# First attention of a two-layer cross-attention kernel: products of two quads of heads put side by side, four PSUM banks dealt out anew

## The diff under test

Five things change together. On TensorE `values(b, 0)` moves from behind `rows(nxt, 1)` to behind `turn(b, 8)`, and `values(b, 1)` from ahead of `turn(b, 8)` to behind it, so that the two stand side by side ahead of `score(b, 5)`. ScalarE's `values_out` of both move accordingly. The banks of the entries from w0 to q12 are dealt out anew. ScalarE's `fill_hi(far, 0)` moves ahead of `turned(b, 0)`. VectorE's `fill_lo(far, 0)` moves ahead of `key_lo(nxt, 1)`.

```diff
@@ PLAN
             ("k3", 1, 0), ("v0", 1, 1), ("p4", 0, 3), ("q4", 0, 0), ("p5", 0, 2), ("q5", 0, 1),
-            ("v1", 1, 0), ("w0", 0, 3), ("p6", 0, 2), ("q6", 0, 1), ("f3", 2, 0), ("p7", 0, 2),
-            ("q7", 0, 1), ("v2", 1, 3), ("v3", 1, 2), ("w1", 0, 1), ("p8", 0, 3), ("q8", 0, 2),
-            ("f4", 2, 0), ("v4", 1, 1), ("k4", 1, 3), ("p9", 0, 1), ("q9", 0, 0), ("p10", 0, 2),
-            ("q10", 0, 0), ("k5", 1, 1), ("p11", 0, 3), ("q11", 0, 2), ("v5", 1, 0), ("p12", 0, 3),
-            ("q12", 0, 2), ("k6", 1, 0), ("p13", 0, 2), ("q13", 0, 1), ("k7", 1, 3), ("p14", 0, 2),
+            ("v1", 1, 0), ("p6", 0, 2), ("q6", 0, 1), ("f3", 2, 0), ("p7", 0, 2), ("q7", 0, 1),
+            ("v2", 1, 3), ("v3", 1, 2), ("p8", 0, 3), ("q8", 0, 1), ("w0", 0, 0), ("w1", 0, 2),
+            ("f4", 2, 3), ("v4", 1, 1), ("k4", 1, 0), ("p9", 0, 3), ("q9", 0, 2), ("p10", 0, 1),
+            ("q10", 0, 2), ("k5", 1, 3), ("p11", 0, 0), ("q11", 0, 1), ("v5", 1, 2), ("p12", 0, 3),
+            ("q12", 0, 1), ("k6", 1, 0), ("p13", 0, 2), ("q13", 0, 1), ("k7", 1, 3), ("p14", 0, 2),
             ("q14", 0, 1), ("w2", 0, 0))
@@ TensorE, batch
                 score(b, 3)
                 turn(b, 5)
                 rows(nxt, 1)
-                values(b, 0)
                 turn(b, 6)
                 fill(far, 3)
 
                 score(b, 4)
                 turn(b, 7)
                 rows(nxt, 2)
                 rows(nxt, 3)
+                turn(b, 8)
+
+                values(b, 0)
                 values(b, 1)
-                turn(b, 8)
-
                 score(b, 5)
@@ ScalarE, batch
                 exp(b, 1)
                 key_hi(nxt, 1)
+                fill_hi(far, 0)
                 turned(b, 0)
-                fill_hi(far, 0)
...
                 queries_hi(nxt)
                 value_out(nxt, 1)
-                values_out(b, 0)
                 turned(b, 6)
...
                 value_out(nxt, 3)
+
+                turned(b, 8)
+                values_out(b, 0)
                 values_out(b, 1)
-
-                turned(b, 8)
                 fill_hi(far, 4)
@@ VectorE, batch
                 turned(b, 0)
+                fill_lo(far, 0)
                 key_lo(nxt, 1)
 
-                fill_lo(far, 0)
                 row_max(b, 2)
```

## The computation

```python
q = (x @ Wq + bq).reshape(B, Tx, HEADS, HEAD_DIM).transpose(0, 2, 1, 3)
k = (xf @ Wk + bk).reshape(B, Txf, HEADS, HEAD_DIM).transpose(0, 2, 1, 3)
v = (xf @ Wv + bv).reshape(B, Txf, HEADS, HEAD_DIM).transpose(0, 2, 1, 3)
scores = jnp.einsum('bhqd,bhkd->bhqk', q * SCALE, k)
probs = jax.nn.softmax(scores, axis=-1)
attn = jnp.einsum('bhqk,bhkd->bhqd', probs, v)
out = attn.transpose(0, 2, 1, 3).reshape(B, Tx, D)
out = out @ Wo + bo      # then layer norm, feed-forward, and the second attention
```

## Where the time went without the edit

| | before |
|---|---|
| median of the runs | 2817.05 us |
| profiled execution, own time | 2816.36 us |
| its span | 2814.6 us |
| TensorE busy over the span | 97% |
| VectorE / ScalarE busy over the span | 58% / 56% |
| TensorE busy from 200 to 1640 us (first attention) | 1426.33 of 1440.00 us |
| VectorE / ScalarE busy in that stretch | 904.44 / 957.03 us |
| granted TensorE clock in that stretch | 1.00 |

### Profiler output for the unedited kernel

How to read it: one execution, slowest core, us unless ns; L and a number is a source line. 1 busy time by engine, 2 the same in 40 slices (tenths; PEclk the granted TensorE clock), 3 DMA queues, 4 the chain that set the end, 5 groups by cost and what they waited for, 6 DMA issues and landing times.

```text
span 2814.6 us, 62041 instructions
## 1 busy us (share of the span) xinstructions
PE 2731.1 (97%) x24324; PEld 2366.8 (84%) x24324; DVE 1636.2 (58%) x3017; ACT 1590.2 (56%) x3438; POOL 289.9 (10%) x365
## 2 busy tenths in 40 slices
PE   8989999999999999999999989999999999799999
PEld 6978888888888888888888868989898989699998
DVE  4146666666666666666666655564646463666664
ACT  2346666666666666666666653433333334477775
POOL 0000000000000000000000000313132322222222
PEclk9999999999999999999999989999999999899999
DMA  6411111111212121212121134341424241755552
GB/s 217 160 56 44 33 39 38 33 44 27 50 26 51 26 51 26 51 26 51 26 51 29 32 82 106 93 111 54 104 60 99 63 95 48 185 153 157 159 159 57
DMA packets 276225, 209.31 MB, mean 74 GB/s; under 512 B 148497, under 2 KB 243089, under 8 KB 275986
## 3 DMA queue, kind: packets, MB, share of 16 engines
q1 hardware_dynamic: 275986, 205.89, 27.5%
HBM read 166.44 MB, written 39.41 MB: 73 GB/s over the span
## 4 chain that ended last, share of the span: by engine, by line
PE 91%; DVE 5%; issue 2%; DMA 1%; ACT 1%; POOL 0%; SPq 0%; POOLq 0%; DVEq 0%; ACTq 0%
PE a_ps L707 14%; PE a_ps L694 14%; PE a_ps L738 11%; PE t_ring L1304 10%; PE t_acc L1310 10%; PE a_ps L725 5%; PE a_ps L756 5%; PE b_sc L1883 4%; PE b_sc L1860 3%; PE a_ps L679 2%; PE t_ring L1285 2%; PE b_ff L1893 2%; PE b_tp L1848 2%; PE q_pq L424 2%; PE t_ring L1356 1%
## 5 line engine op out<-in xcount | busy, mean ns | idle before, releaser
L986 DVE TENSOR_REDUCE a_nmax<-a_ps 100x1 f32<-100x722 f32 x512 | 459.5, 903 | 116.1 <-PE a_ps L725 116.1
L994 DVE COPY a_pT<-a_ps 128x300 f32<-128x300 f32 x512 | 238.9, 467 | 386.0 <-PE a_ps L738 384.9
L863 ACT ACTIVATE a_pr<-a_ps,a_nmax 100x722 f32<-100x722 f32 x512 | 440.0, 860 | 23.5 <-DVE a_nmax L986 18.0
L707 PE MATMUL a_ps<-wv_hl,a_cT 128*128 128x512 f32 (+1 forms) x1728 | 436.7, 400 | 0.0
L738 PE MATMUL a_ps<-ident,a_pr 100*128 100x100 f32 (+1 forms) x3072 | 365.4, 255 | 18.2 <-DVE a_cT L963 14.1
L707 PEld LDWEIGHTS a_ps<-wv_hl,a_cT 128*128 128x128 f32 (+1 forms) x1728 | 304.0, 182 | 71.3 <-issue 0.2
L738 PEld LDWEIGHTS a_ps<-ident,a_pr 100*128 100x128 f32 (+1 forms) x3072 | 287.7, 139 | 87.5 <-issue 75.4
L854 ACT ACTIVATE a_pT<-a_ps 128x300 f32<-128x300 f32 x512 | 215.6, 421 | 198.7 <-PE a_ps L738 192.6
L1304 PE MATMUL t_ring<-t_zT,t_w 128*128 128x320 f32 x1920 | 295.8, 309 | 6.1 <-DVE t_zT L1466 6.1
L1304 PEld LDWEIGHTS t_ring<-t_zT,t_w 128*128 128x128 f32 x1920 | 289.3, 189 | 12.6 <-issue 7.2
L1310 PE MATMUL t_acc<-t_w,t_h_hl 128*128 128x512 f32 x1200 | 285.7, 390 | 0.0
(11 more groups left out here) (155 smaller groups left out, 3785.6 us busy)
## 6 DMA issues: line engine op xcount, KB each, us to landing
cn<-in_ctx_dram SPq DMA_DIRECT2D x48, 960.0 KB
t_w_raw<-in_L_xattn_W_dram SPq DMA_DIRECT2D x96, 256.0 KB, 2.8
b_cn<-in_ctx_dram SPq DMA_DIRECT2D x16, 960.0 KB
folded_queries<-t_wide SPq DMA_DIRECT2D x10, 960.0 KB, 5.6
b_tq<-folded_queries SPq DMA_DIRECT2D x64, 150.0 KB
xn<-in_x_dram SPq DMA_DIRECT2D x8, 800.0 KB
queries<-q_q SPq DMA_DIRECT2D x8, 800.0 KB, 4.5
a_qn<-queries SPq DMA_DIRECT2D x32, 200.0 KB, 5.4
```

Source lines behind the costliest of these rows:

```text
L707: last = nc.tensor.matmul(out[0:rows_of(t), :], cT[b.par][:, x, k, P * t:P * t + rows_of(t)], keep.wv_hl[:, y, k, :], start=(k, x, y) == ( ...
L863: nc.scalar.activation(pr[:, h % 4, :].rearrange("n (c m) -> n c m", c=2), scores(h % 2), ACT.Exp, bias=nmax[:, b.par, h:h + 1], accum_out ...
L986: nc.vector.tensor_reduce(nmax[:, b.par, h:h + 1], scores(h % 2), AX.XY, ALU.max, negate=True).then_inc(max_ready, 1)
L994: nc.vector.tensor_copy(pT[:, (h // 4) % 2, h % 4, 0:TB, :], turned_half(h, 0)[:, 0:AV].rearrange("p (t n) -> p t n", n=N)).then_inc(pT_re ...
```

## Expected

The prediction took TensorE to bound the first attention's stage, nearly without idle time. It summed +28 us over 31 batches, less 13 for the removed wait, to about +14 us: 2830 us, range 2818 to 2840.

## Timing with the edit

The edit hardly moved the run time (+0.49%).

| | before | after |
|---|---|---|
| median of five runs | 2816.86 us | 2830.22 us |
| lowest, highest | 2813.05, 2820.19 | 2825.59, 2834.10 |
| profiled execution, own time | 2816.36 us | 2834.10 us |
| its span | 2814.6 us | 2832.3 us |
| TensorE busy from 200 to 1640 us | 1426.33 us | 1406.60 us |

The ratio is 1.0049, with a 95% interval of 1.0037 to 1.0061: the change makes the kernel about 13 us slower.

The account below looks back on a forecast made before the run.

Parts of the forecast that it names:

- The wait of turned heads (transposed probabilities) for a context piece: First attention: TensorE's 29 waits for VectorE's half of a context piece, 13.6 us, mostly go; about -13 us.
- The fourth context piece will wait until ScalarE has emptied value tile 1: Ahead of the fifth score block: TensorE arrives 1.34 us earlier, about 910.6, and waits until about 911.9; nothing gained.
- The stretch behind it grows by one set of products: Behind the fifth score block: 1.18 us more, less 0.16 and about 0.1; +0.9 us a batch.
- its two small terms: Stretch behind the fifth score block: 0.16 us for an entry saved and about 0.1 for products side by side.
- 28 us less 13: First attention, 31 batches: +28 us from the longer stretch, less 13 from the removed wait; about +14 us.
- The later buffers have slack: Buffers after the fourth context piece, by the new bank order: slack of a microsecond or more.
- The way to the other side: ScalarE's emptying of the value tile moves forward with TensorE; both savings stand, 2794 us; faster by over 0.2%: 0.13.
- The saving on the array itself: TensorE entering products from full tiles costs about 0.16 us; two entries go, 0.3 us a batch, about 10 in all, without waits.

## Review

### Why the prediction was right

**The cause.** The change makes the kernel 13.4 us slower (2816.86 to 2830.22 us, ratio 1.0049) because the time that it frees on TensorE becomes idle time in front of a PSUM bank. The fourth context piece (f3 in the table) lands in bank 0, which holds value tile 1 (v1), and ScalarE empties that tile only behind two exponentials and the conversion of the queries. With the first quad's products taken out of the way TensorE reaches this bank earlier and stands idle 1.15 us in every batch, while the products are paid for once more in the next stretch. With that context piece put in another bank, and all else of the change kept but the bank of value tile 2, which takes its place, the kernel took 2800.77 us: 29 us less. With the banks of the change, and only value tile 1 emptied ahead of the queries, the wait fell from 33 to 11 us in all and the kernel took 2808.79 us, 21 us less. That leaves the wait as the cause.

**What the prediction said, step by step.**

- *The wait of turned heads (transposed probabilities) for a context piece, 13.6 us, goes; about -13 us.* With the earlier filling alone the kernel took 2801.72 us against 2818.14, 16 us less, and its trace has no such wait left. Over the 31 batches from the first score block to the last batch's first its trace is 13.2 us shorter.
- *The fourth context piece will wait until ScalarE has emptied value tile 1, so that nothing is gained ahead of the fifth score block.* Forecast: ready at about 910.6 and held until 911.9, so about 1.3 us. Measured: 1.15 us listed as idle, and 5.63 us from the fourth to the fifth score block against 5.64 before. From start to start the piece follows the turned head ahead of it by 1.83 us, and by 0.52 us where its bank is free: 1.31 us of waiting.
- *The stretch behind it grows by one set of products, +0.9 us a batch: 1.18 less 0.16 less 0.1.* Measured: 7.38 to 8.27 us, +0.89. The sum is right, its two small terms are not. The two sets of products side by side take 2.20 us, 0.15 less than apart. The saved entry into the products gives 0.09 us, and the turned head that now stands ahead of them is 0.06 us shorter than it was ahead of the score block.
- *28 us less 13, so about +14 us; 2830 us.* Measured: with the products moved and the banks dealt out anew, and no earlier filling, 2844.22 us, +26, and +28.4 us over the 31 batches in the trace; the whole change +13.4, 2830.22 us.
- *The later buffers have slack.* The trace after the change lists only two other waits of TensorE from 200 to 1640 us, 0.3 and 0.2 us, once each. How much slack there is was not measured; with the context piece in a free bank 0.3 us a batch came back at the next turned head.
- *The way to the other side was that ScalarE's emptying moves forward with TensorE.* It did not: it begins 4.55 us after the fourth score block, and 4.56 before. The 2794 us set for that case have no run; with the bank freed instead it was 2800.77 us.

**What made it foreseeable.** The row of the context piece in the profile before showed no idle time, and the list of waits named none for it. But its start, 911.92 us, stood right behind the end of ScalarE's emptying, 911.86. These 0.06 us are hardly slack: after the change, where the piece does wait, it starts 0.05 us behind that end (915.92 to 915.97). So the emptying all but set the pace of this stretch before the change too, without one idle row to show it, and it becomes a wait as soon as the work ahead of it leaves. The question to ask of work that moves away is what its time was covering.

**The saving on the array itself** was real but smaller than forecast. The 0.16 us for entering the products from full tiles came from nine value matmuls that take 2.26 us ahead of products and 2.10 ahead of a turned head. But the first nine stand behind a turned head, the others behind keys. After the change the nine in the first place, behind a turned head and now ahead of one, take 2.17 us (911.97 to 914.14), and the eighteen of the next stretch take 4.27 us where they took 4.36 ahead of products. Like for like the entry costs 0.09 us. The Trainium skill, in "TensorEngine Tiling (Array Packing)", section "Key Properties", states that changing the tiling mode drains TensorE; these rows agree with a cost at such an entry, 0.09 us, and do not show what it is made of.

**What the sum left out.** It took all batches alike. In the traces the last batch, in which TensorE has nothing else to do, is 5.2 us longer (45.95 to 51.17 us), its TensorE at a mean granted clock of 0.67 against 0.74. The start, up to the first score block, is 3.3 us shorter (181.34 to 178.07 us). These cancel in part, so it is partly luck that the forecast number is met within a microsecond.

How much of either is due to the change can be told in part from the traces, of which there is one for each of six kernels. The last batch takes 43.5 and 46.0 us in the two with the products apart, and 47.8 to 51.2 us in the four with them side by side. In the first two (the kernel before and the earlier filling alone) TensorE does the same work in the same order there, at mean granted clocks of 0.84 and 0.74, so some 2.5 us lie between executions. At the start the two with the old banks have a wait of 0.77 us for ScalarE's emptying of a value tile, and the four with the new ones have not. It is worth 1.0 us from start to start; where the rest of the 3.3 us comes from stays open.

**What the pair is worth.** With the context piece in a free bank the full change takes 2800.77 us, the earlier filling alone 2801.72 us, and those two can't be told apart. Between batches the pair does gain: 46.65 us from batch to batch (905.71 to 952.36) against 46.89 (905.40 to 952.29), and 4.9 us over the 31 batches (1445.0 against 1449.9). Its last batch, though, is 6.0 us longer in these traces (49.5 against 43.5). So what improves this kernel is the earlier filling.

### What to carry to other kernels

Before moving work out of a stretch, ask which chain through other engines ends that stretch: if the next operation there starts within a tenth of a microsecond of the release it needs, the time you free becomes idle time, and the work costs its time anew where you put it. With banks dealt from a table, look at what each entry's bank held last, who empties it and behind what; here two bank numbers were worth 29 us. When a change has two parts, run each alone: this one bundled a gain of 16 us with a loss of 26 us.

The Trainium skill, in "Perfetto Trace Analysis", section "Optimization Strategy", advises to find the gaps on the busiest engine and what ends them. In the trace of the kernel before this leads to the wait of 0.47 us. The 0.06 us between two engines are no gap; they were found by laying the end of one engine's row beside the start of the other's.

### What the runs showed of the hardware

In the last batch of the first attention the same 443 matmuls kept TensorE busy for 35.71 us after the change and for 32.32 us before, with granted clocks of 0.74 before and 0.67 after. Most of its groups there come at one of two speeds: a score block of twelve matmuls has 0.75 us at 2.4 GHz (granted clock 1.00) and 1.23 us at 1.2 GHz (0.50), and 48 product matmuls 1.24 and 2.23 us. The 96 side by side, 2.27 us in the full batches, took 3.99 us across both levels. Ahead of the slow ones TensorE had been idle several times, 0.4 to 2.3 us at a stretch. In the full batches, with idle pieces of up to 1.15 us once in 47.72 us, the granted clock stayed at 1.00. So a stretch with many short waits pays for them twice here, in idle time and in slower matmuls. How much it pays differs between executions: with the same work in the same order, 28.34 us busy at 0.84 with the earlier filling alone, 32.32 us at 0.74 before.
